# Sixteen-head attention layers: queries and keys projected once and placed in head slots by 0/1 products, with a step of its own for each small job

## What was changed

- Queries and keys are each projected once (one product, channels not in slots) and split once into a high part (ScalarE) and a rest (VectorE). Sixteen float32r products with 0/1 matrices then put both parts into head slots, and ScalarE copies the four results out. The 0/1 matrices are a constant of 128 x 2048 float32 which each layer loads and VectorE converts.
- In the layer with the mask, the masking product of the query-side units is gone: VectorE adds the mask and takes the maximum in one instruction, one for each of the two halves of a unit. The key-side units keep their masking product.
- A turn has 16 steps. Each small job has a step of its own in the table `AT`, counted from its chunk's first unit (a negative one lies in an earlier turn), and all turns are written out, without a hardware loop. The waits for the two shared banks are set anew.
- The bias of the output is added by GpSimd instead of VectorE. Rows that come back from a scored feed-forward layer are multiplied and added in one instruction a tile.

```diff
-            if self.mix.name != "f0":
-                score = self.hold.score[:, k, bass.ds(b * TB, TB)].unsqueeze(2).to_broadcast([P, TB, D])
-                adds.link(self.nc.vector.tensor_tensor(rows, rows, score, ALU.mult))
-            adds.link(self.nc.vector.tensor_tensor(xb, xb, rows, ALU.add))
+            if self.mix.name == "f0":
+                adds.step(self.nc.vector.tensor_tensor(xb, xb, self.back[:, k, b * TB:(b + 1) * TB, :], ALU.add))
+            else:
+                for t in range(b * TB, (b + 1) * TB):
+                    adds.step(self.nc.vector.scalar_tensor_tensor(
+                        out=x[:, t, :], in0=self.back[:, k, t, :], scalar=self.hold.score[:, k, t:t + 1], in1=x[:, t, :],
+                        op0=ALU.mult, op1=ALU.add))
+            adds.settle()
...
+AT = {
+    "turn x": -15, "keep x": -16, "keys": -14, "high keys": -14, "rest of keys": -13, "queries": -10,
+    "high queries": -10, "rest of queries": -9, "k rows 0": -11, "keep k rows 0": -11, "k rows 1": -6,
+    "keep k rows 1": -5, "q rows 0": -2, "keep q rows 0": -3, "q rows 1": 4, "keep q rows 1": 4, "values": 10,
+    "keep values": 12, "maxima 0": 18, "take maxima 0": 18, "maxima 1": 23, "take maxima 1": 24, "sums 0": 28,
+    "sums 1": 31, "sums 2": 34, "sums 3": 38, "keep sums 0": 37, "keep sums 1": 38, "turn sums": 41,
+    "normalise sums": 42, "turn normalised": 48, "keep normalised": 48, "output": 53, "add output": 53,
+    "gather": -42, "arrive": -28, "deviate": -27, "normalise x": -19, "add bias": -11, "spread keys 0": -10,
+    "spread keys 1": -4
+}
+FIRST_TURN = min(AT.values()) // UNITS
+LAST_TURN = B - 1 + max(max(AT.values()), 2 * UNITS + LAG - 1) // UNITS
+def due(job, t, k):
+    c = t - AT[job] // UNITS
+    return c if AT[job] % UNITS == k and 0 <= c < B else None
+def unit_by_key(t, k):
+    c, n = t - 1 - (k < LAG), (k - LAG) % UNITS
+    return (c, n) if 0 <= c < B else (None, n)
...
                     pool.wait_ge(alone_zeroed, 1)
+                pool.wait_ge(nb.rstd_ready, min(c + 2, B) * 2)
+                if hw.biased:
+                    pool.wait_ge(bias_added, c + 1)
...
+            def add_bias(c):
+                pool.wait_ge(nb.ready, c + 1)
+                need(pool, alone_ready[1], c)
+                xb = x[:, c * TB:(c + 1) * TB, :]
+                nc.gpsimd.tensor_tensor(xb, xb, b_o[:].unsqueeze(1).to_broadcast([P, TB, D]), ALU.add).then_inc(bias_added, 1)
...
+                        add_bias(c)
+                    if (c := due("gather", t, k)) is not None:
+                        need(pool, alone_ready[0], c - 1)
+                        arriving.gather(c)
+                        arriving.landed(pool, c)
+                        pool.sem_inc(arriving.arrived, 1)
...
+            def scores_by_key(c, n):
+                gp, kt, hh = unit_of(n)
+                if n % 8 == 0:
+                    pe.wait_ge(less_ready[gp], c + 1)
+                need(pe, p_ready, c * UNITS + n - 1)
                 if hw.masked:
-                    nc.tensor.matmul(out[:], ident_b[:], mask[:, side_of_mask, tile:tile + 1, :].to_broadcast([P, 2, S]),
+                    nc.tensor.matmul(st_ps[n % 2][:], ident_b[:], mask[:, kt:kt + 1, :].to_broadcast([P, 2, S]),
                                      start=True, stop=False, skip_group_check=True)
...
+                if n % 8 == 0:
+                    pe.wait_ge(rows_ready[Q][gp], c + 1)
+                    pe.wait_ge(alone_ready[gp], c + 1)
+                need(pe, sn_read, c * UNITS + n - 1)
+                for g in range(2):
+                    last = nc.tensor.matmul(sn_ps[n % 2][:, g, :], q_rows[:, c % 2, gp * 2 + g, qt * P:(qt + 1) * P],
+                                            k_alone[:, c % 2, gp * 2 + g, hh, :], start=True, stop=True)
+                last.then_inc(sn_done, 1)
...
+                else:
+                    pe.wait_ge(rows_ready[K][0], c + 1)
+                nc.tensor.matmul(side[0][:, 0:S], w_qk[:, i, :], xn_t[:] if i == Q else ctx_t[:, c % 2, :],
+                                 start=True, stop=True).then_inc(proj_done[i], 1)
...
+            def to_rows(c, i, gp):
+                out_bank = side[1 if i == Q and gp == 1 else 0]
+                pe.wait_ge(rest_ready[i], c + 1)
+                if i == K and gp == 1:
+                    pe.wait_ge(rest_ready[Q], c + 1)
+                elif i == Q and gp == 0:
+                    pe.wait_ge(rows_ready[K][1], c + 1)
+                elif i == Q and c == 0:
+                    pe.wait_ge(xt_ready, 2)
+                elif i == Q:
+                    pe.wait_ge(less_ready[0], c)
+                for g in range(2):
+                    out = out_bank[:, g * S:(g + 1) * S]
+                    nc.tensor.matmul(out, placed[:, i, 0, gp * 2 + g, :], high[:, i, :], start=True, stop=False)
+                    last = nc.tensor.matmul(out, placed[:, i, 1, gp * 2 + g, :], rest[:, i, :], start=False, stop=True)
+                last.then_inc(rows_done[i][gp], 1)
...
+            def high_part(c, i):
+                act.wait_ge(proj_done[i], c + 1)
+                for gp in range(2):
+                    need(act, rows_done[i][gp], c)
+                nc.scalar.activation(high[:, i, :], side[0][:, 0:S], ACT.Identity, bias=b_qk[:, i:i + 1]).then_inc(high_ready[i], 1)
+            def keep_rows(c, i, gp):
+                act.wait_ge(rows_done[i][gp], c + 1)
+                if i == K:
+                    need(act, alone_ready[gp], c)
+                    nc.scalar.activation(k_rows[:, gp * 2:gp * 2 + 2, :].rearrange("p g s -> p (g s)"), side[0][:], ACT.Identity,
+                                         bias=ones[:]).then_inc(rows_ready[K][gp], 1)
...
+            def rest_part(c, i):
+                dve.wait_ge(high_ready[i], c + 1)
+                nc.vector.scalar_tensor_tensor(out=rest[:, i, :], in0=side[0][:, 0:S], scalar=b_qk[:, i:i + 1],
+                                               in1=high[:, i, :].bitcast(F32), op0=ALU.add, op1=ALU.subtract).then_inc(rest_ready[i], 1)
...
+                    need(dve, max_steps, c * MAX_STEPS)
+                dve.wait_ge(sn_done, c * UNITS + n + 1)
+                if hw.masked:
+                    need(dve, sn_read, c * UNITS + n - 1)
+                    apart(dve)
+                    for g in range(2):
+                        last = nc.vector.tensor_tensor_reduce(
+                            out=masked[:, n % 2, g], in0=sn_ps[n % 2][:, g, :], in1=mask_q[:, qt, :], op0=ALU.add, op1=ALU.max,
+                            scale=1.0, scalar=-3e38, accum_out=neg_max[:, qt, gp * 2 + g, hh:hh + 1])
+                else:
+                    last = nc.vector.tensor_reduce(neg_max[:, qt, gp * 2:gp * 2 + 2, hh], sn_ps[n % 2][:], AX.X, ALU.max,
+                                                   negate=True)
+                last.then_inc(sn_read, 1)
...
+    place = np.zeros((D, 2, 2, G, HG, SLOT), np.float32)
+    for d in range(D):
+        head, at = divmod(d, HD)
+        for i, copies in enumerate(((0, 0, 1), (0, 1, 0))):
+            for n, part in enumerate(copies):
+                place[d, i, part, head // HG, head % HG, n * HD + at] = 1.0
+    z["heads_place"] = place.reshape(D, 2, 2, G, P)
```

More of the change, by code:

```diff
@@ L1199, in heads_layer @@
         arriving = Arriving(nc, mem, mix, hold, slots_y)
[L1200 removed]
+        w_qk = mem.sbuf("w_qk", [P, 2, D])
+        place = mem.sbuf("place", [P, 2, 2, G, P])
         w_v = mem.sbuf("w_v", [P, D])
@@ L1252, in heads_layer @@
         pv_done = mem.sem("pv_done")
-        ot_ready = mem.sem("ot_ready")
+        ot_ready = [mem.sem(f"ot_ready_{gp}") for gp in range(2)]
         on_done = mem.sem("on_done")
@@ L1262, in heads_layer @@
         block = stack.enter_context(nc.Block())
-        consts = [(w_qk, "w_qk"), (w_v, "w_v"), (w_o, "w_o"), (b_v, "b_v"), (b_o, "b_o"), (b_qk, "b_qk"),
-                  (b_low, "b_low"), (low, "low")]
+        consts = [(w_qk, "w_qk"), (w_v, "w_v"), (w_o, "w_o"), (b_v, "b_v"), (b_o, "b_o"), (b_qk, "b_qk")]
         if hw.masked:
             consts.append((mask_in, "mask"))
+        Q, K = 0, 1
+        MAX_STEPS = 5 if hw.masked else 4
         def need(engine, sem, value):
-            if not isinstance(value, int) or value > 0:
+            if value > 0:
                 engine.wait_ge(sem, value)
[L1273 to L1285, removed]
         def unit_of(n):
@@ L1292, in _ @@
         def _(sync):
+            sync.dma_start(place[:], a["heads_place"]).then_inc(const_in, 16)
+            sync.dma_start(ones[:], a["heads_ones"]).then_inc(const_in, 16)
             for t, n in consts:
                 sync.dma_start(t[:], a[hw.name + "_" + n]).then_inc(const_in, 16)
-            def load(c, j):
+            for c in range(B):
                 need(sync, v_done, c - 1)
[L1298 to L1304, removed]
+                need(sync, proj_done[K], c - 1)
```

(160 more changed lines are left out.)

408 lines of the change are left out of this document (131 added, 277 removed).

## The program it belongs to

```python
qh = _split_heads(q @ W_q.T)          # q = layernorm(x), k = v = ctx_1024
kh = _split_heads(k @ W_k.T)
vh = _split_heads(v @ W_v.T)
scores = jnp.einsum('bhqd,bhkd->bhqk', qh, kh) / np.sqrt(DK)
scores = jnp.where(mask == 0, jnp.float32(-1000000000.0), scores)
attn = jax.nn.softmax(scores, axis=-1)
out = jnp.einsum('bhqk,bhkd->bhqd', attn, vh)
out = out.transpose(0, 2, 1, 3).reshape(q.shape[0], q.shape[1], D)
return out @ W_o.T
```

## Where the time went without the edit

| what | us |
|---|---|
| time, median of 3 runs | 1616.93 (1613.29 to 1616.95) |
| the profiled execution: its own time, its span | 1617.33, 1615.3 |
| PE, DVE, ACT, POOL busy in the span | 1103.3, 870.2, 619.6, 567.4 |
| DVE copy of the maxima (L1621), once a chunk: first start in the first of the two layers, last in the second | 339.6, 901.3 |
| last masking product of a query-side unit in the first layer starts (L1342) | 518.1 |
| first constant load and first score unit of the first layer | 294.67, 321.26 |

### One profiled run, no edit

One profiled execution on the slowest core, in us unless ns is written; L12 is line 12 of the kernel. 1 busy time (PEld: TensorE's weight loads), 2 busy tenths in 40 slices (PEclk: granted clock), 3 DMA queues, 4 the chain that ended last, 5 costly groups with the idle time before them and its releaser, 6 DMA issues. The chain is left out here.

```text
span 1615.3 us, 26143 instructions
## 1 busy us (share of the span) xinstructions
PE 1103.3 (68%) x7472; PEld 889.6 (55%) x7473; DVE 870.2 (54%) x2643; ACT 619.6 (38%) x1127; POOL 567.4 (35%) x717
## 2 busy tenths in 40 slices
PE   3366419489999519858888726999999877513860
PEld 1255319367777418836566514888878765303650
DVE  2367524377666322257677477777777225431433
ACT  1211103335555302325555516777777523201320
POOL 1011142332221033342322038677776501144226
PEclk9655559699999759969999957999999988756985
DMA  7100011600000001200000020000000012001212
GB/s 237 25 20 17 5 38 55 222 11 11 7 7 1 5 26 41 60 21 11 11 6 4 1 86 1 1 1 0 0 1 1 1 48 80 5 29 46 60 54 72
DMA packets 57991, 53.64 MB, mean 33 GB/s; under 512 B 18321, under 2 KB 53681, under 8 KB 56626
## 3 DMA queue, kind: packets, MB, share of 16 engines
q1 hardware_dynamic: 52370, 29.49, 6.4%
q10 hardware_dynamic: 1440, 14.71, 2.2%
q0 software_dynamic: 4096, 8.40, 1.8%
HBM read 38.83 MB, written 13.63 MB: 32 GB/s over the span
## 5 line engine op out<-in xcount | busy, mean ns | idle before, releaser
L1806 POOL TENSOR_SCALAR pk_ones_y<-pk_iota,pk_y_t 128x128 f32<-128x128 f32 x256 | 228.1, 909 | 94.8 <-DVE pk_y_t L1975 94.8
L1546 ACT ACTIVATE h_p_t<-h_st_ps 128x512 f32<-128x512 f32 x256 | 149.8, 601 | 154.6 <-PE h_st_ps L1360 152.8
L1638 DVE TENSOR_REDUCE h_neg_max<-h_sn_ps 128x2 f32<-128x512 f32 x256 | 171.8, 687 | 51.0 <-PE h_sn_ps L1350 48.5
L1320 POOL CAST h_k_alone<-h_qk 32x512 fp32r<-32x512 f32 x128 | 77.9, 609 | 265.8 <-PE h_st_ps L1360 222.9
L1350 PE MATMUL h_sn_ps<-h_k_alone,h_qk 128*128 128x256 f32 x512 | 140.3, 363 | 20.4 <-DVE h_neg_max L1638 17.5
L1360 PE MATMUL h_st_ps<-h_q_less,h_k_alone 128*128 128x256 f32 x512 | 127.7, 335 | 4.2 <-ACT h_p_t L1546 4.2
L1350 PEld LDWEIGHTS h_sn_ps<-h_k_alone,h_qk 128*128 128x128 f32 x512 | 93.2, 200 | 41.6 <-DVE h_neg_max L1638 25.6
L1846 PEld LDWEIGHTS pk_g_ps<-pk_by_token,pk_ones_y 128*128 128x128 f32 x1024 | 115.6, 192 | 0.4
L1846 PE MATMUL pk_g_ps<-pk_by_token,pk_ones_y 128*128 128x64 f32 x1024 | 115.2, 275 | 0.0
L1836 PE MATMUL pk_d_ps<-pk_xn_t,pk_down 128*128 128x256 f32 x384 | 91.2, 395 | 14.2 <-ACT pk_acts L1874 14.2
L1360 PEld LDWEIGHTS h_st_ps<-h_q_less,h_k_alone 128*128 128x128 f32 x512 | 88.9, 192 | 19.4 <-ACT h_p_t L1546 11.4
(11 more groups left out here) (408 smaller groups left out, 2426.0 us busy)
## 6 DMA issues: line engine op xcount, KB each, us to landing
f_w<-in_f_w ACTq DMA_DIRECT2D x4, 2048.0 KB, 10.0
f_w<-in_f_w ACTq DMA_DIRECT2D x1, 4096.0 KB, 12.2
slots_x<-all_zeros SPq DMA_DIRECT2D x1, 2560.0 KB, 13.1
f3e_xs<-slots_x SPq DMA_DIRECT2D x40, 64.0 KB, 1.8
slots_y<-f3e_ys SPq DMA_DIRECT2D x40, 64.0 KB, 1.6
h_ctx_t<-in_ctx_t SPq DMA_DIRECT2D x16, 128.0 KB, 2.4
f0e_xs<-slots_x SPq DMA_DIRECT2D x24, 64.0 KB, 1.8
slots_y<-f0e_ys SPq DMA_DIRECT2D x24, 64.0 KB, 1.6
```

The costliest lines, as they stand in the source:

```text
L1320: last = nc.gpsimd.tensor_copy(k_alone[rows, j, gp * 2:gp * 2 + 2, hh, :], qk[rows, j, 1, gp * 2:gp * 2 + 2, :])
L1546: nc.scalar.activation(p_t[:, n % 8], st_ps[n % 2][:], ACT.Exp, scale=hw.scale).then_inc(p_ready, 1)
L1638: nc.vector.tensor_reduce(neg_max[:, qt, gp * 2:gp * 2 + 2, hh], sn_ps[k % 2][:], AX.X, ALU.max, negate=True).then_inc(sn_read, 1)
L1806: last_one = nc.gpsimd.tensor_scalar(out=ones_y[:, j, 1, group, :], in0=iota[:], scalar1=y_t[:, 1, group:group + 1], scalar2=None, op0=ALU ...
```

## On the chip

Run time went down by 5.2%.

The changed kernel takes 1530.32 us (median of 4 runs, 1529.34 to 1533.14), the kernel before 1616.26 us beside it. The ratio is 0.9475, with a 95% interval from 0.9456 to 0.9493: about 86 us less.

What follows compares the result with a forecast made beforehand. The prediction took TensorE to set the pace in both sixteen-head layers. From 1617 us it took 38 for full turns and 4 for the ends, added 8 for the start: 1583 us, range 1553 to 1608.

Steps and rivals of the forecast that it cites:

- the turn of layer 2: Second sixteen-head layer: TensorE, busy 20.09 of 24 us, sets the pace; a turn estimated at 24.7 us goes to 22.0.
- The turn of layer 1: First sixteen-head layer: TensorE near 21.5 us, VectorE near 19 with more waits; a turn goes from 25.7 to 22.9 us.
- Full turns: Seven full turns in each sixteen-head layer: 7 x 2.8 + 7 x 2.7 = 38 us saved.
- the ends: First and last turns of the sixteen-head layers: 4 us saved.
- the start: Constant load of 1 MB, VectorE's conversion and longer chain before the first unit: about 4 us a layer, 8 us added.
- The mask product: First layer, TensorE: masking product of 16 query-side units removed, 0.46 against 0.24 us a unit, 3.5 us a turn saved.
- The splits: VectorE, both layers: eight splits of 477 ns a turn become two, minus 2.9 us a turn.
- The other side: Masked maximum takes 1.5 us a unit, not 0.9; stricter bank waits eat layer 2's gain: 1648 us; slower, chance 0.09.
- Written-out turns: Turns of the two layers written out without the hardware loop: counted as nothing.

## Review

### Why the prediction was wrong

The prediction was 1583 us (1553 to 1608); the kernel takes 1530.32 us. The direction was right, the size less than half: 33 us forecast, 86 measured.

**The main cause of the measured outcome.** TensorE works through a fixed order, and the change leaves it almost nothing to wait for, and in the layer with the mask less to do. In layer 2, which gained 52.7 of the 85 us, the stops went: over the seven full turns TensorE was idle 25.9 of 173.2 us before and 4.0 of 128.4 us after. With them went stretches of 3.4 us at the lower clock (1.2 GHz), four in these turns, each about 1 us after a stop of over 2 us; two turns of the kernel before with its loop written out, one with such a stretch and one without, took 26.4 and 24.8 us, so they are worth about 6 us by estimate. In layer 1, which gained 31.9 us, TensorE was idle only 6.0 of 179.9 us before. There most of the gain of a turn is work taken away, the mask product of the query-side units: put back alone, it brings the middle turn from 21.9 to 25.2 us, of 26.5 before the change, and the kernel to 1546.6 us, 16 us more.

What else is worth how much was tested by putting stand-ins into the changed kernel. The last four key-side units of a chunk at the end of the turn again, not beside the next chunk: 1551.6 us, 21 us more. Each split of queries and keys done four times in a row, so that ScalarE and VectorE each do eight a chunk again: 1575.9 us, 45.5 us more. As much extra work on both engines, but spread over the turn and feeding nothing: 1541.0 us, 10.7 us more. So work in a burst on the way from one product to the next costs several times the same work beside it. Mask, key-side units and fourfold splits together: 1609.4 us, 79 of the 86 us. The old loop, written out in the kernel before, gave 5 us (1612.4 against 1617.5, ratio 0.9971, interval 0.9954 to 0.9987).

These are prices in the changed kernel, and it is not shown that they are the shares of the gain. In layer 1 the three add up to 17.3 + 9.2 + 18.2 = 44.7 us, more than the 31.9 gained. In layer 2 the stops were others before the change: its products waited 14.0 us for maxima, 11.3 us of it in five stops of 2.16 to 2.54 us while VectorE dealt with the arriving rows of a coming chunk, and none is listed as waiting for a split. With the three parts undone they wait 9.6 us for splits. The change gives the arriving rows other steps, and no run put those back. How the gain of layer 2 divides between the splits, the places of the jobs and the overlap stays open.

**The step that failed: the turn of layer 2.** The prediction read 20.09 us of TensorE busy in 24 us as "TensorE sets the pace", so that little could be gained, and put the new turn at 22.0 us, 2.7 less than 24.7. The mean turn came to 18.3 us, 6.4 less, with products that by its own count were only 0.7 us fewer. TensorE did not set the pace there; it stood for other engines. The busy time of the kernel before held the tails of matmuls behind which TensorE stood, and products at the lower clock: two products of a score unit show 0.40 us while the next starts after 0.24 us, and a middle turn of 27.1 us showed 23.0 us busy for as many products as now take 18.5 us. A count by spacing would have shown it, and so would the weight loads, which filled only 60% of the stretch in layer 2 against 78% in layer 1. The Trainium skill says so in "Perfetto Trace Analysis", in its opening note: for judging how close a kernel is to its limit, matmul busy time is a bad metric because matmuls are pipelined, and the busy share of the weight loads is one to use. The trace agrees: with TensorE really full the share is 83% in layer 2 and 81% in layer 1.

**The turn of layer 1.** The prediction's new sum for TensorE, 21.5 us, was nearly right: a middle turn takes 21.9 us, the mean turn 21.1. It then added 1.4 us because VectorE stood "close behind" with more waits, and took 22.9. There were no such waits: VectorE was busy 18.0 us of a turn, near its 19, and TensorE was not idle. Even with 20.57 of 21.90 us of VectorE busy, in the run with spare operations spread over the turn, TensorE had no idle time in layer 1 and the turn stayed the same.

**The sizes of the terms.** Full turns: 38 us forecast, 77 measured; this one term is 39 of the 53 us by which the forecast missed. The parts before and behind the full turns: 4 less for the ends and 8 more for the start forecast, together 8 less measured (to the first chunk's maxima +2.0 us in layer 1 and -4.8 in layer 2, the ends -2.0 and -3.1). In this, the start up to the first score unit, forecast at +8 for the 1 MB load and its conversion, came to about -1 (26.6 to 27.1 us after the start in layer 1, 26.9 to 25.4 in layer 2): the load landed in 4.9 us and the conversion took 1.18 us. The shorter split chain may have given that back: with each split done four times the first unit came 3.3 and 4.8 us later. The mask product: 3.5 us a turn forecast, 3.3 measured with it put back (25.2 against 21.9). Over the layer it is worth 17.3 us.

**The splits.** The prediction had them as 2.9 us less load on an engine off the path. The load fell by about that, from 19.6 to 17.0 us of VectorE in a middle turn of layer 2, though not to the 15 us forecast, since the 24 us that the forecast started from were less than a middle turn. But the load is not all that counts: in the kernel before, VectorE stood 18.7 us in the seven full turns of layer 2 for high parts of splits, and in the changed kernel a burst of splits made products wait.

**The other side.** The prediction's strongest way to a slower kernel was a masked maximum of 1.5 us a unit. It takes 0.84 us (421 ns for each half). Its first guess of 0.9 us was right.

**Written-out turns** were counted as nothing and are about 5 us in the kernel before, most of it in layer 2 (251.3 to 246.8 us).

### What to carry to other kernels

Do not take TensorE's busy time for its work. Take the spacing of the starts in a full stream, or the share of the weight loads, and what is left of the turn is time in which TensorE stands or runs at the lower clock, which better places for the jobs of other engines can win back; here the turn of layer 2 lost 6 us of 25. When an engine with free time is given less to do, ask whether the pacing engine waits for each of its results: six operations a turn put in a burst inside such a chain cost 45 us, six of the same size beside it 11 us. And when a pipeline has steps in which only one of its two streams runs, let the other stream's next chunk run beside them.

### What the runs showed of the hardware

- A fused add and maximum of 128x256 from PSUM with a float32 mask from SBUF took 421 ns, less than the 477 ns of the three-operand operation of the same size that the estimate was drawn from.
- VectorE converted a constant of 128x2048 float32 to float32r in 1.18 us.
- After a float32r product of 128x256 the next started in 0.12 us; a float32 projection of the same shape took 0.45 us.
- About 1 us after four stops of TensorE of 2.16 to 2.22 us its granted clock fell to the lower level for 3.4 us; after one of 2.54 us it did not. Of two otherwise like turns, the one with such a stretch took 26.4 us, the other 24.8 us.
